# Message stages of a graph network: transposing doubled rows, and softmax weights loaded through DRAM

### What is the reference?

```python
fs = (h @ W).reshape(N_NODES, H, D)                  # H = 4, D = 64
el = jnp.einsum('nhd,hd->nh', fs, al)
er = jnp.einsum('nhd,hd->nh', fs, ar)
e = leaky_relu(el[src_e] + er[dst_e], 0.2)
m = segment_max(e, dst_e)
ex = exp(e - m[dst_e])
denom = segment_sum(ex, dst_e)
alpha = ex / denom[dst_e]
msg = alpha[:, :, None] * fs[src_e]
rst = segment_sum(msg, dst_e) + b.reshape(1, H, D)
return rst.sum(axis=1)
```

### What was edited?

The gathered rows are no longer scaled before they are transposed. ScalarE writes each row twice side by side (`twice`), TensorE transposes that with four transposes a group, and VectorE multiplies the transposed rows, read from PSUM, by the weights: for heads 0 and 2 on partitions 0 to 63, heads 1 and 3 on partitions 64 to 127, along the edges. For that the softmax stage stores the weights to `alpha_rows` in DRAM instead of transposing them back, and the message stage loads them, for each group, with two transfers of 256 KB, each of which puts the same two rows on 64 partitions; there are three slots for it. `ring` and its copy are left out: the second matmul takes the sums from `wide`. In the first three layers ScalarE, in place of VectorE, stages the rows. The order of TensorE's step changes to message, transposes, next rows.

```diff
@@ -110,6 +110,7 @@
     tables = [dram(f"table{l}", [2 * EP, ROW]) for l in range(L - 1)] + [dram(f"table{L - 1}", [N + EP, D])]
     x_dst = dram("x_dst", [P, TILES * D])
     node_rows = dram("node_rows", [N, 2 * D])
+    alpha_rows = dram("alpha_rows", [H, EP])
 
     top = ExitStack()
 
@@ -600,7 +601,7 @@
 
         got_mem.close()
 
-        def softmax_weights(l, alpha):
+        def softmax_weights(l):
 
 
             with ExitStack() as st:
@@ -623,7 +624,7 @@
                 shifted = sem(st, f"shifted_{l}")
                 exped = sem(st, f"exped_{l}")
                 alpha_q = sem(st, f"alpha_q_{l}")
-                alpha_t = sem(st, f"alpha_t_{l}")
+                alpha_saved = sem(st, f"alpha_saved_{l}")
                 block = st.enter_context(nc.Block())
 
                 @block.vector
@@ -682,10 +683,12 @@
                     link(v.tensor_tensor(fwd[:], fwd[:], logit[:, 1], ALU.add))
                     link(v.reciprocal(fwd[:], fwd[:]))
                     v.tensor_tensor(logit[:, 0], logit[:, 0], fwd[:], ALU.mult).then_inc(alpha_q, 1)
-                    to = alpha[:].rearrange("p (s b) h -> p s b h", b=CT)
-                    for n, (b0, b1) in enumerate(((0, 4), (4, CT))):
-                        v.wait_ge(alpha_t, n + 1)
-                        link(v.tensor_copy(to[:, :, b0:b1], bank[4 + n][:, 0:(b1 - b0) * Q].rearrange("p (b s h) -> p s b h", s=CH, h=H)))
+                @block.sync
+                def _(sp):
+                    sp.wait_ge(alpha_q, 1)
+                    for h in range(H):
+                        sp.dma_start(alpha_rows[h].rearrange("(s e) -> s e", s=CH), logit[h:Q:H, 0]).then_inc(alpha_saved, 16)
+                    sp.wait_ge(alpha_saved, 16 * H)
 
                 @block.scalar
                 def _(s_):
@@ -715,38 +718,31 @@
                         t.wait_ge(chained, n + 1)
                         t.matmul(bank[2][0:Q, 0:1], chain[:, n, 0, 0:Q], ones[0:1, 0:1], start=True, stop=True).then_inc(carry_t, 1)
                         t.matmul(bank[2][0:Q, 1:2], chain[:, n, 1, H:H + Q], ones[0:1, 0:1], start=True, stop=True).then_inc(carry_t, 1)
-                    t.wait_ge(alpha_q, 1)
-                    for b in range(CT):
-                        last = t.transpose(bank[4 + b // 4][:, (b % 4) * Q:(b % 4 + 1) * Q], logit[:, 0, b * P:(b + 1) * P], ident[0:Q, 0:Q])
-                        if b == 3:
-                            last.then_inc(alpha_t, 1)
-                    last.then_inc(alpha_t, 1)
-
-        def messages(l, alpha):
+
+        def messages(l):
 
 
             width = ROW if l < L - 1 else D
             first_row = EP if l < L - 1 else N
             with ExitStack() as st:
-                scaled = mem(st, f"scaled_{l}", [P, 2, TPG, H, D])
+                alpha = mem(st, f"alpha_{l}", [P, 3, 2, GE])
+                twice = mem(st, f"twice_{l}", [P, 2, TPG, 2, D])
                 scaled_t = mem(st, f"scaled_t_{l}", [P, 2, 2, GE])
-                ring = mem(st, f"ring_{l}", [P, 2, GE])
                 rows = mem(st, f"rows_{l}", [P, 2, TPG, width])
                 x_again = mem(st, f"x_again_{l}", [P, 2, TPG, D]) if l == L - 1 else None
                 keep = mem(st, f"keep_{l}", [D, 2, GE], U8)
                 keep_in = [sem(st, f"keep_in_{l}_{s}") for s in range(2)]
                 x_in = [sem(st, f"x_in_{l}_{s}") for s in range(2)]
                 saved = [sem(st, f"saved_{l}_{s}") for s in range(2)]
-                scaled_ready = sem(st, f"scaled_ready_{l}")
-                scaled_in_psum = sem(st, f"scaled_in_psum_{l}")
+                alpha_in = [sem(st, f"alpha_in_{l}_{s}") for s in range(3)]
+                twice_ready = sem(st, f"twice_ready_{l}")
+                edge_in_psum = sem(st, f"edge_in_psum_{l}")
                 scaled_t_ready = sem(st, f"scaled_t_ready_{l}")
                 message_ready = sem(st, f"message_ready_{l}")
                 summed = sem(st, f"summed_{l}")
-                ring_ready = sem(st, f"ring_ready_{l}")
                 rows_in_psum = sem(st, f"rows_in_psum_{l}")
                 rows_ready = sem(st, f"rows_ready_{l}")
                 x_added = sem(st, f"x_added_{l}")
-                act_paced = sem(st, f"act_paced_{l}")
                 sp_paced = sem(st, f"sp_paced_{l}")
                 block = st.enter_context(nc.Block())
                 last_step = l == L - 1
@@ -762,6 +758,13 @@
                             sp.sem_inc(sp_paced, 1)
                             sp.dma_start(x_again[:, s], x_dst.rearrange("p (t f) -> p t f", f=D)[:, bass.ds(g * TPG, TPG)]).then_inc(x_in[s], 16)
 
+                    def load_alpha(k, g, s, turn):
+                        sp.wait_ge(scaled_t_ready, at(k, back=3))
+                        sp.sem_inc(sp_paced, 1)
+                        of = alpha_rows[:, k * GE:(k + 1) * GE].rearrange("(q a) e -> a q e", a=2)
+                        for a in range(2):
+                            sp.dma_start(alpha[a * D:(a + 1) * D, k % 3], of[a].unsqueeze(0).broadcast_to([D, 2, GE])).then_inc(alpha_in[k % 3], 16)
+
                     def save(k, g, s, turn):
                         sp.wait_ge(x_added if last_step else rows_ready, at(k))
                         sp.sem_inc(sp_paced, 1)
@@ -770,20 +773,21 @@
 
                     for s in range(2):
                         sp.sem_inc(saved[s], 32)
-                    pipelined(sp, ((1, load), (4, save)))
+                    pipelined(sp, ((1, load), (0, load_alpha), (4, save)))
                     sp.wait_ge(saved[0], 16 * (G // 2 + 1) + 32)
                     sp.wait_ge(saved[1], 16 * (G // 2) + 32)
 
                 @block.vector
                 def _(v):
-                    for signal in (scaled_ready, summed, rows_ready, x_added):
+                    for signal in (scaled_t_ready, summed, x_added) + ((rows_ready,) if last_step else ()):
                         v.sem_inc(signal, AHEAD)
 
                     def scale(k, g, s, turn):
-                        tiles = bass.ds(g * TPG, TPG)
-                        v.wait_ge(scaled_in_psum, at(k, back=2))
-                        v.tensor_tensor(scaled[:, s], edge[:, tiles, 0:D].unsqueeze(2).broadcast_to([P, TPG, H, D]),
-                                        inner(alpha[:, tiles], [P, TPG, H, D]), ALU.mult).then_inc(scaled_ready, 1)
+                        v.wait_ge(alpha_in[k % 3], 32 * (k // 3 + 1))
+                        v.wait_ge(edge_in_psum, at(k))
+                        v.wait_ge(message_ready, at(k, back=2))
+                        v.tensor_tensor(scaled_t[:, s], bank[6 + s][:].unsqueeze(1).broadcast_to([P, 2, GE]), alpha[:, k % 3],
+                                        ALU.mult).then_inc(scaled_t_ready, 1)
 
                     def scan(k, g, s, turn):
                         v.wait_ge(keep_in[s], turn * 16 + 16)
@@ -796,50 +800,42 @@
                         v.wait_ge(rows_in_psum, at(k))
                         v.wait_ge(saved[s], turn * 16 + 32)
                         here = bank[4 + s][:, 0:TPG * width].rearrange("p (t w) -> p t w", w=width)
-                        if not last_step:
-                            v.tensor_copy(rows[:, s], here).then_inc(rows_ready, 1)
-                        if last_step:
-                            v.tensor_tensor(rows[:, s], here, const_row[:].unsqueeze(1).broadcast_to([P, TPG, D]), ALU.add).then_inc(rows_ready, 1)
-                            v.wait_ge(rows_ready, at(k))
-                            v.wait_ge(x_in[s], turn * 16 + 16)
-                            v.tensor_tensor(rows[:, s], rows[:, s], x_again[:, s], ALU.add).then_inc(x_added, 1)
+                        v.tensor_tensor(rows[:, s], here, const_row[:].unsqueeze(1).broadcast_to([P, TPG, D]), ALU.add).then_inc(rows_ready, 1)
+                        v.wait_ge(rows_ready, at(k))
+                        v.wait_ge(x_in[s], turn * 16 + 16)
+                        v.tensor_tensor(rows[:, s], rows[:, s], x_again[:, s], ALU.add).then_inc(x_added, 1)
 
                     v.memset(wide[0:D, 0:1], 0.0).then_inc(sp_paced, 1)
-                    pipelined(v, ((0, scale), (2, scan), (3, stage)))
+                    pipelined(v, ((1, scale), (2, scan)) + (((3, stage),) if last_step else ()))
 
                 @block.scalar
                 def _(s_):
                     s_.preload_act_table_set(ACT_TABLES)
-                    for signal in (scaled_t_ready, ring_ready):
+
+                    def stage(k, g, s, turn):
+                        s_.wait_ge(rows_in_psum, at(k))
+                        s_.wait_ge(saved[s], turn * 16 + 32)
+                        s_.activation(rows[:, s], bank[4 + s][:, 0:TPG * width].rearrange("p (t w) -> p t w", w=width), ACT.Copy).then_inc(rows_ready, 1)
+
+                    def double(k, g, s, turn):
+                        s_.wait_ge(edge_in_psum, at(k, back=2))
```

(41 more changed lines are left out.)

### Where does the old version spend its time?

The page is one execution under the profiler, slowest core; times in us unless marked ns, Lnnn a source line. Parts: engine busy times, 40 slices in busy tenths (PEclk is TensorE's granted clock), DMA queues, the critical chain, the costliest instruction groups (busy, mean ns, idle before and its releaser), DMA issues. The chain is left out here.

```text
span 3698.9 us, 38277 instructions
## 1 busy us (share of the span) xinstructions
PE 2372.8 (64%) x10796; PEld 1534.6 (41%) x10796; DVE 2290.9 (62%) x3949; ACT 1234.6 (33%) x2587; POOL 1394.2 (38%) x1389
## 2 busy tenths in 40 slices
PE   1656666739967857967863994573995777101275
PEld 1445444525545644535543552332552333001265
DVE  3445454467646667746656763346875887757398
ACT  0222222214322223422221440011432554756287
POOL 4656556100165620036650006661006552577200
PEclk9999999979956568966675995555996887555698
DMA  2222222201134420124440111110222221122264
GB/s 52 70 75 74 76 76 77 66 8 47 50 76 106 106 74 28 48 51 103 109 98 28 46 47 29 28 30 10 79 75 53 65 66 43 45 67 71 90 201 148
DMA packets 310384, 248.81 MB, mean 67 GB/s; under 512 B 149841, under 2 KB 258640, under 8 KB 310155
## 3 DMA queue, kind: packets, MB, share of 16 engines
q1 hardware_dynamic: 266270, 197.56, 17.7%
q0 software_dynamic: 43904, 48.80, 7.3%
HBM read 125.76 MB, written 118.06 MB: 66 GB/s over the span
## 5 line engine op out<-in xcount | busy, mean ns | idle before, releaser
L907 POOL DMA_INDIRECT edge<-table,row_of_source x588 | 601.6, 1023 | 1168.0 <-POOLq L730 833.6
L848 PE MATMUL banks<-scaled_t,w_heads 128*64 128x512 f32 x784 | 380.9, 608 | 0.0
L792 DVE TENSOR_TENSOR_SCAN wide<-keep,wide,banks 64x512 f32<-64x512 uint8 x196 | 249.5, 1273 | 189.2 <-issue 161.6
L1210 POOL DMA_INDIRECT edge<-table,row_of_x x196 | 189.3, 966 | 388.9 <-POOLq L131 259.5
L958 PEld LDWEIGHTS banks<-w_edge_full,wide 128*128 128x128 f32 x1176 | 227.4, 287 | 179.8 <-issue 155.1
L958 PE MATMUL banks<-w_edge_full,wide 128*128 128x72 f32 x1176 | 235.3, 369 | 103.4 <-DVE self_logit L1009 78.1
L186 POOL DMA_INDIRECT edge<-in_x_dram,src_row x196 | 194.5, 992 | 227.4 <-DVE norm L486 140.2
L951 PE MATMUL banks<-wide,w_row 128*64 128x512 f32 x294 | 260.0, 986 | 30.5 <-issue 13.0
L1469 POOL DMA_INDIRECT node_rows<-rows_conv,scatter_row x196 | 215.6, 1100 | 154.0 <-ACT rows_conv L1507 84.9
L973 PE MATMUL banks<-w_node,n_norm_t 65*128 65x64 f32 x784 | 159.8, 372 | 173.6 <-ACT n_norm_t L1072 86.1
L826 ACT ACTIVATE ring<-wide 128x512 f32<-128x512 f32 x196 | 123.6, 630 | 426.1 <-DVE wide L792 426.1
(11 more groups left out here) (298 smaller groups left out, 4701.4 us busy)
## 6 DMA issues: line engine op xcount, KB each, us to landing
node_rows<-x_out SPq DMA_DIRECT2D x97, 256.0 KB
wide<-node_rows SPq DMA_DIRECT2D x48, 512.0 KB, 3.6
table<-chain_rows SPq DMA_DIRECT2D x147, 136.0 KB
table<-rows SPq DMA_DIRECT2D x147, 136.0 KB, 2.3
nodes<-in_x_dram SPq DMA_DIRECT2D x97, 128.0 KB
table<-x_out SPq DMA_DIRECT2D x97, 128.0 KB
out_dram<-n_soft SPq DMA_DIRECT2D x48, 256.0 KB
sources<-src_pad SPq DMA_DIRECT2D x49, 196.0 KB
```

The source lines that it names most:

```text
L792: v.tensor_tensor_scan(out=wide[0:D, bass.ds(g * GE + 1, GE)], data0=keep[:, s], data1=bank[2 + s][0:D], initial=wide[0:D, bass.ds(g * GE, ...
L848: last = t_.matmul(bank[2 + s][0:D], w_heads[:, l, pair], scaled_t[:, s, pair], start=pair == 0, stop=pair == 1)
L907: pool.indirect_dma_start(out=edge[:, at_tile], out_offset=None, in_=tables[l], in_offset=bass.IndirectOffsetOnAxis(ap=row_of_source[:, at ...
```

### How fast was the old version?

| what | value |
|---|---|
| time, median of 3 runs (lowest to highest) | 3710.51 us (3698.02 to 3719.37) |
| time of the profiled execution | 3700.72 us |
| span of its profile | 3698.9 us |
| message stage of layer 0, 809 to 994 us: PE busy, DVE busy, ACT busy of 185.0 us | 183.53, 131.51, 78.48 us |
| the same stage: granted TensorE clock, DMA share, GB/s | 0.98, 0.14, 44 |
| message stage of layer 3, 2589 to 2774 us: PE, DVE, ACT busy of 185.0 us | 178.01, 147.56, 74.88 us |
| the same stage: granted TensorE clock, DMA share, GB/s | 0.97, 0.26, 77 |

### What was expected?

TensorE was taken to set the pace in the first three message stages, the open alpha load in the last; 3710 - 69 (first three) + 178 (last) + 6 (way through DRAM) = 3825 us, range 3765 to 3890.

### Faster or slower?

Slower: a run takes 7.8% more time than it did.

The changed kernel takes 3995.56 us (median of 10; 3983.36 to 4008.21) against 3709.8 us (10 runs of the kernel before, 3689.51 to 3719.37): ratio 1.0779, 95% interval 1.0755 to 1.0804. It is slower by 286 us; 115 us were forecast.

A forecast was written before the change was run, and what follows sets the result against it.

The forecast's parts named there:

- Last layer, load open in every group: Last message stage: SyncE's queue waits for x_added, leaving the whole alpha transfer open; 7.4 us a group, 49 groups, +178 us.
- First three layers, load hidden: First three message stages: alpha load, issued nearly two VectorE rounds ahead, mostly hides; 3.3 us a group, 147 groups, -69 us.
- Half the transposes save about 0.5 us a group: TensorE's step in the message stages: four transposes in place of eight save half of 0.97 us, about 0.5 us a group.
- The other outcome that the forecast named: Weights arrive in time in the last stage too: all 196 groups at about 3.25 us, 3615 us; chance of faster 0.09.
- Way through DRAM at the start of each stage: Start of each message stage: the softmax weights' way through DRAM costs about 1.5 us a layer, +6 us.
- The amount of data and TensorE's clock: Experiments' rivals: data volume binds (alpha load first: 3800 us or more); transfers or lower clock slow layer 3 (above 7 us).

### Why the forecast had the direction right and the size wrong

The main cause of the 286 us is where the new load of the softmax weights stands in SyncE's queue. The queue issues in order, and before it reaches the load for group i it waits for a late step of VectorE: in the last layer for the second addition of group i-3 (the one that adds x), which VectorE makes immediately before it needs the weights of group i, and in the first three layers for the scan of group i-3. With the wait for the addition and the small load of x that hangs on it moved behind the load of the weights, in the last layer alone, the kernel took 3813.49 us, 182 us less than 3995.56. With the load first in the queue's step in all layers it took 3700.56 us, the time of the kernel before (ratio 0.9992, 0.9965 to 1.002), with the same bytes on the same queue.

- **Last layer, load open in every group: right in kind, too small.** The forecast gave 7.4 us a group in place of 3.77, or +178 us; the loop ran at 8.48 us and cost +227 us. The terms that were mis-sized are the landing and the issues. The landing after the second issue was put at 3 us, estimated from one 512 KB transfer of another stage (3.6 us from its issue); it took 3.7 us (median). The two issues were put at 0.45 us each, a figure that the forecast drew from no row; they took 0.6 us each. The wait from the addition to the scaling was 5.46 us in the group looked at, where the terms of the forecast make 4.2; the work of VectorE behind it, 3.2 us, was as forecast. One load of 512 KB on 128 partitions in place of two of 256 KB on 64 each cut this wait to 4.43 us and the whole time to 3896.73 us, so the split alone costs 99 us (the one load moved the same bytes, with other heads' weights on half of the partitions). What it saved is about what the issuing grew shorter by (1.22 to 0.37 us): after the end of the last issue the one load landed in 3.6 us, hardly sooner. Reading from separate addresses (in pieces of 4 KB, not 2) in place of shared rows left the landing at 4.1 us from issue.
- **First three layers, load hidden: wrong, and this is the step that failed in kind.** The forecast took the load as issued nearly two VectorE rounds ahead and so hidden, and put 3.3 us a group, -69 us. It counted the queue's wait in the last layer but not the one in these layers: the load is queued behind the load of `keep`, which waits until the scan of group i-3 is over. From there VectorE has one round to make, one scaling and one scan, some 2.4 us of work, before it needs the weights. The trace shows 5.5 us from the end of that scan to the scaling, so two groups took 7.9 us and the loops 4.0 us a group: slower than the 3.74 of before, +37 us in sum. With the load first in the queue, one round earlier, these layers ran at 3.27 us, so the gain that the forecast put there is real once the load is hidden.
- **Half the transposes save about 0.5 us a group: right, but not seen in the changed kernel.** With the weights loaded for three groups a layer only (the others scaled by old weights), the first layers ran at 3.28 us a group and the last at 3.49, and the kernel took 3661.16 us. So scaling from PSUM, staging on ScalarE and TensorE's new order cost nothing that takes the gain back; the load did. The other outcome that the forecast named, 3615 us if the weights always arrive in time, is 46 us below this.
- **Way through DRAM at the start of each stage: mis-sized.** +1.5 us a layer was put, from no row; 3.8 to 5.4 us were measured (from the start of the softmax stage's last product to the first scan, 11.7 us before and 16.7 us after in layer 0), 18.6 us in all. In layer 0 the issues of the four stores alone took 3.28 us, and VectorE then waited 4.91 us for the first load.
- **The amount of data and TensorE's clock are not the cause.** With the load first in the queue the loops moved 202 GB/s at a DMA share of 0.78, where the slower loops had moved 168 GB/s at 0.66. In the last layer, where TensorE was busy for 256 of 409 us, the mean granted clock was 0.70; with the load first it was 0.94 there (172.66 of 217 us), and with three loads a layer 1.00 (160.61 of 168 us). VectorE, which sets the pace of that loop, waited for the load 261 us and before its scans for TensorE 2 us, so the lower clock did not lengthen it.

The sum of the forecast, -69 + 178 + 6, came out as +37 + 227 + 19. The largest error is the sign of the first term (106 us), then the open load in the last layer (49 us). That the kernel became slower at all was forecast for the right reason in the last layer; the first three layers, which were to make up for part of it, lost time too. Putting the load first in the queue brings the time back to that of the kernel before and not below it: the first three loops are then 68 us shorter than before, but the last is still 35 us longer, with VectorE waiting for the load in 47 of 49 groups, and the four starts are 18 us longer.

The Trainium skill, "SBUF — State Buffer", says in "Can I just issue two DMAs to hit both halves?" that two transfers, one on each half of the partitions, serialize, and that all 16 ports are reached only by one transfer over all 128. Here the two loads did cost more than the one, but by about the time that the second issue adds; no run here shows the ports.

Open is why 512 KB landed in 3.6 us in another stage of the kernel before and in 4.1 us here; that stage loads longer runs and has other traffic beside it, and these were not separated. Nor did a run change the issuing alone: that it makes up nearly all of what the split costs is read from the times of issue and landing.

### What carries over to other kernels?

A load that is prefetched by three slots is only as early as the last wait in front of it in its queue: for each load, write down the event that the queue was held for, the step of the engine that needs the data, and the work of that engine between the two. If that work is less than issue plus landing, the difference comes back every round. Moving the load ahead of the other waits can be worth more than making it cheaper: here 295 us against the 99 us of one load in place of two. The issues count as well: on a chain like this one a second load of the same group costs its own issue, 0.6 us here, in every round.

### What did the runs show of the hardware that was not expected?

- 256 KB to 64 partitions and 512 KB to 128 partitions landed in the same 4.1 us (medians; of two half loads the first took 3.8 to 3.9 us and the second 4.3 us). The packets of 2 KB took 127 ns in the mean with two half loads and 108 ns with one whole load (loop of layer 0).
- Issuing one load of 256 KB took SyncE's queue 0.57 to 0.60 us (medians), and one of 512 KB 0.52 us in the first layers and 0.37 us in the last.
- 64 partitions reading the same two rows of DRAM were as fast as reading separate rows: a landing of 4.1 us in both, 127 ns for a packet of 2 KB with shared rows and 268 ns for one of 4 KB with separate ones.
- VectorE scales 1024 elements a partition from PSUM in 1.22 us, the time it took from SBUF before (1.21 us).
